# Cross attention and a routed mixture of experts in fp32: one scatter for every tile step, shared down products in plain fp32, and the normalisations on ScalarE

### What does this kernel compute?

```python
# B=4, L=256 rows, D=256; context 4 x 256 x 128; everything fp32
x = x + attend(layernorm(x), ctx, Wq, bq, Wk, bk)   # softmax((ctx Wq' + bq)(ctx Wk' + bk)') applied to the 256 columns
h = layernorm(x)                                    # 1024 tokens
scores = softmax(h @ gate_w.T)                      # 16 experts
weights, indices = top_k(scores, 4)
dense_w = zeros.at[token, indices].add(weights)
for e in range(16):                                 # inner width 176
    y += dense_w[:, e] * ((silu(h @ w1[e].T + b1[e]) * (h @ w3[e].T + b3[e])) @ w2[e].T + b2[e])
z = (silu(h @ sw1.T + sb1) * (h @ sw3.T + sb3)) @ sw2.T + sb2      # shared part, inner width 352
out = x + y + z
```

### Which lines change?

- **Results.** Before, a block had one scatter, 32 in all, and its result stayed in a ring of 20 slots. Now each of the 47 steps has its own scatter from a ring of four slots (`RING`). VectorE copies the whole product, and the rows that aren't the step's own get a goal beyond the bound, which the indirect DMA skips. A copy into a slot waits for the scatter of four steps before. Goals by step are made with one transpose and one small product (`turn_goal`, `pick_goal`, `goal_table`), and the tile steps on TensorE begin after them.
- **Gathers.** There are still 32, into 20 slots under the old condition. Before, 24 were issued ahead, and then gather `t + 24` and scatter `t` in turn. Now 14 are issued ahead, and then gather `j + 14` and scatter `j` in turn.
- **Shared part.** The down product takes fp32 operands as they are, so ScalarE's and GpSimd's splits of `h` and `sw2` are gone. The six steps go by token half and then chunk. All three weight chunks have their own buffers and are loaded ahead of the expert weights.
- **Normalisations.** ScalarE does them as scale and bias, where VectorE did them, and GpSimd makes the bias (`-mean * rstd`). Exponents of the logits are taken later.

```diff
+SKIP = 2 * CH * P
 RING = 4
 GROUP = 8
-RRING = 20
-GATHERS, SCATTERS = 8, 4
+BRING = 20
+GATHERS, AHEAD = 8, 14
...
             for c in range(SC):
-                at_least(sp, raw_free, c - 1)
-                sp.dma_start(raw[:, c % 2, :], wpack[c]).then_inc(raw_in[c % 2], 16)
-                if c == 1:
-                    for e in range(WRING):
-                        load_expert(e)
-                    for b in range(B):
-                        sp.wait_ge(xn2_ready, b + 1)
-                        sp.dma_start(rows[b * L:(b + 1) * L, :].rearrange("(t p) d -> p t d", p=P),
-                                     xn2[:, 2 * b:2 * b + 2, :]).then_inc(rows_out, 16)
-                    sp.wait_ge(attn_done, B)
-                    sp.dma_start(arena[0:IH, :], w2_in).then_inc(w2_in_s, 16)
+                sp.dma_start(raw[:, c, :], wpack[c]).then_inc(raw_in[c], 16)
+            for e in range(WRING):
+                load_expert(e)
+            for b in range(B):
+                sp.wait_ge(xn2_ready, b + 1)
+                sp.dma_start(rows[b * L:(b + 1) * L, :].rearrange("(t p) d -> p t d", p=P),
+                             xn2[:, 2 * b:2 * b + 2, :]).then_inc(rows_out, 16)
+            sp.wait_ge(attn_done, B)
+            sp.dma_start(arena[0:IH, :], w2_in).then_inc(w2_in_s, 16)
...
+                pool.wait_ge(done, b + 1)
+                pool.tensor_tensor(shift_[:, tiles], minus_mean[:, tiles], result_[:, tiles],
+                                   ALU.mult).then_inc(all_done, 1)
...
-            def low(i, slot):
-
-                pool.wait_ge(h_hi_ready, i + 1)
-                at_least(pool, down_done, i - 1)
-                pool.tensor_tensor(h_lo[:, slot, :], h[:, slot, :], h_hi[:, slot, :].bitcast(F32),
-                                   ALU.subtract).then_inc(h_lo_ready, 1)
-
-            split_low_up(0, 0)
-            split_low_down(0, 0)
+            split_low_up(0)
             for b in range(B):
-                inverse_std(b, mv2, veps2, rstd2, stat2_ready, eps2_ready, rstd2_ready)
-            split_low_up(1, 1)
-            split_low_down(1, 1)
-            low(0, 0)
-            low(1, 1)
-            split_low_up(2, 0)
-            low(2, 0)
-            split_low_down(2, 0)
+                second_std(b)
+            split_low_up(1)
+            split_low_up(2)
+
+            last_result = pool.to_reg(CH * P - 1)
 
             def gather(t):
 
                 at_least(pool, gathered[t % GATHERS], 16 * (t // GATHERS))
-                at_least(pool, t_xt, t - RRING + E if t >= RRING else 0)
-                pool.indirect_dma_start(out=blocks[:, t % RRING, :], out_offset=None, in_=rows[:, :],
+                at_least(pool, t_xt, t - BRING + E if t >= BRING else 0)
+                pool.indirect_dma_start(out=blocks[:, t % BRING, :], out_offset=None, in_=rows[:, :],
                                         in_offset=bass.IndirectOffsetOnAxis(ap=fetch_i[:, t:t + 1], axis=0)
                                         ).then_inc(gathered[t % GATHERS], 16)
 
-            def scatter(t):
-
-                at_least(pool, scattered[t % SCATTERS], 16 * (t // SCATTERS))
-                pool.wait_ge(t_result, min(t + E, TILES))
+            def scatter(j, slot):
+
+                pool.wait_ge(t_result, j + 1)
                 pool.indirect_dma_start(out=results[:, :],
-                                        out_offset=bass.IndirectOffsetOnAxis(ap=goal_i[:, t:t + 1], axis=0),
-                                        in_=result[:, t % RRING, :], in_offset=None).then_inc(scattered[t % SCATTERS], 16)
+                                        out_offset=bass.IndirectOffsetOnAxis(ap=goal_i[:, j:j + 1], axis=0),
+                                        in_=result[:, slot, :], in_offset=None, bounds_check=last_result,
+                                        oob_is_err=False).then_inc(scattered[slot], 16)
 
...
+            for t in range(AHEAD):
                 gather(t)
             pool.wait_ge(goal_ready, 1)
-            for t in range(BLOCKS):
-                if t + ahead < BLOCKS:
-                    gather(t + ahead)
-                scatter(t)
+
+            def tile(j, slot, par):
+                if j + AHEAD < BLOCKS:
+                    gather(j + AHEAD)
+                scatter(j, slot)
+
+            each_tile(tile)
...
+            def normalise(b, src, scale, bias_, dst, ready, done):
+                act.wait_ge(ready, b + 1)
+                for t in (2 * b, 2 * b + 1):
+                    ins = act.activation(dst[:, t, :], src[:, t, :], ACT.Identity, scale=scale[:, t:t + 1],
+                                         bias=bias_[:, t:t + 1])
+                ins.then_inc(done, 1)
...
+            def goal_table():
+
+                dve.wait_ge(goal_picked, 1)
+                link(dve.scalar_tensor_tensor(goal[:], bank[:, PICK, GOAL], -float(SKIP), mine[:], ALU.add, ALU.mult))
+                dve.tensor_scalar(goal_i[:], goal[:], float(SKIP), None, ALU.add).then_inc(goal_ready, 1)
...
 
                 dve.wait_ge(silu_ready, i + 1)
                 dve.wait_ge(h3_done, i + 1)
-                at_least(dve, h_lo_ready, i - 1)
-                dve.scalar_tensor_tensor(h[:, slot, :], bank[:, H3, :], bias[:, c_slot, 1:2], silu[:, slot, :],
+                at_least(dve, down_done, i - 1)
+                dve.scalar_tensor_tensor(h[:, slot, :], bank[:, H3, :], raw[:, i % SC, BIAS + 1:PACK], silu[:, slot, :],
                                          ALU.add, ALU.mult).then_inc(h_ready, 1)
 
             residual(0)
             residual(1)
...
             def copy_result(j, slot, par):
                 dve.wait_ge(t_down, j + 1)
-                at_least(dve, t_result, j)
-                link(dve.copy_predicated(merged[:], mine[:, j:j + 1].broadcast_to((P, D)), bank[:, DOWN + par, 0:D]))
-                home = dve.value_load(plan[0:1, 1, j:j + 1], min_val=0, max_val=RRING - 1)
-                if RRING <= j < RRING + BLOCKS:
-                    dve.wait_ge(scattered[(j - RRING) % SCATTERS], 16 * ((j - RRING) // SCATTERS + 1))
-                dve.tensor_copy(result[:, bass.ds(home, 1), :].rearrange("p a d -> p (a d)"), merged[:]).then_inc(t_result, 1)
+                if j >= RING:
+                    dve.wait_ge(scattered[slot], turn_of(j) - 16)
+                dve.tensor_copy(result[:, slot, :], bank[:, DOWN + par, 0:D]).then_inc(t_result, 1)
...
             def leave(i):
 
-                c, th = i // TH, i % TH
-                if th == 0:
-                    pe.wait_ge(down_ready, c + 1)
-                pe.wait_ge(h_lo_ready, i + 1)
+                th, c = i // SC, i % SC
+                pe.wait_ge(h_ready, i + 1)
                 for t in range(TT // TH):
                     cols = slice(t * P, (t + 1) * P)
-                    for n, (r, a) in enumerate(((h_hi, w_hi), (h_lo, w_hi), (h_hi, w_lo))):
-                        ins = pe.matmul(bank[:, th * KD + t // 2, t % 2 * D:(t % 2 + 1) * D], r[:, th, cols],
-                                        a[:, c % 2, W2:BIAS], start=c == 0 and n == 0 and t % 2 == 0,
-                                        stop=c == SC - 1 and n == 2, skip_group_check=True)
+                    ins = pe.matmul(bank[:, th * KD + t // 2, t % 2 * D:(t % 2 + 1) * D], h[:, i % 2, cols],
+                                    raw[:, c, W2:BIAS], start=c == 0 and t % 2 == 0, stop=c == SC - 1,
+                                    skip_group_check=True)
                 ins.then_inc(down_done, 1)
...
+            def pick_goal():
+
+                pe.wait_ge(goal_copied, 1)
+                pe.wait_ge(blocks_marked, 1)
+                pe.matmul(bank[:, PICK, GOAL], goal_t[:], of_block[:], start=True, stop=True).then_inc(goal_picked, 1)
...
+            pe.wait_ge(goal_ready, 1)
             turn_x(0, 0, 0)
             turn_x(1, 1, 1)
-            pe.wait_ge(owners_ready, 1)
             pe.wait_ge(w2_in_s, 16)
...
```

More of the change, by code:

```diff
@@ L77, in build @@
         bank = ctx.enter_context(nc.psum_tensor("bank", [P, 8, 512], F32))
-        H1, H3 = (4, 7, 4, 7, 4, 4), 5
+        H1, H3 = 4, 5
         CNT = 6
         INV = slice(256, 256 + 2 * BLOCKS)
+        PICK, GOAL_T, GOAL = 7, slice(0, P), slice(P, P + JW)
         SUMS = 6
@@ L106, in build @@
         rstd2 = sb("rstd2", [P, TT])
+        shift = sb("shift", [P, TT])
+        shift2 = sb("shift2", [P, TT])
+        minus_mean = sb("minus_mean", [P, TT])
         minus_half = sb("minus_half", [P, 2])
@@ L150, in build @@
         fetch_i = sb("fetch_i", [P, BLOCKS], I32)
-        goal_i = sb("goal_i", [P, BLOCKS], I32)
+        goal_f = sb("goal_f", [P, BLOCKS])
+        goal_t = sb("goal_t", [BLOCKS, P])
+        of_block = sb("of_block", [BLOCKS, JW])
+        goal = sb("goal", [P, JW])
+        goal_i = sb("goal_i", [P, JW], I32)
         edge = sb("edge", [P, 2, E])
@@ L165, in build @@
         above = sb("above", [P, JW])
[L166 to L173, removed]
+        mine = sb("mine", [P, JW])
```

(235 more changed lines are left out.)

37 lines of the change are left out of this document (12 added, 25 removed).

### What does the profiler show before the change?

One profiled execution on the slowest core, in us unless ns is written; L12 is line 12 of the kernel. 1 busy time (PEld: TensorE's weight loads), 2 busy tenths in 40 slices (PEclk: granted clock), 3 DMA queues, 4 the chain that ended last, 5 costly groups with the idle time before them and its releaser, 6 DMA issues.

```text
span 232.2 us, 4442 instructions
## 1 busy us (share of the span) xinstructions
PE 201.4 (87%) x1086; PEld 166.8 (72%) x1086; DVE 152.5 (66%) x461; ACT 89.0 (38%) x236; POOL 89.2 (38%) x103
## 2 busy tenths in 40 slices
PE   2967866999948898999999999989999999987685
PEld 1456744688837796777778999878899899866452
DVE  0599999579495677777775565756556556640385
ACT  0557433531321454555553333324334334329000
POOL 0156342031574887700003477753433443433000
PEclk9999999599797999999999999999999999996598
DMA  6930028656114578875613344543223322111996
GB/s 232 378 144 1 12 98 208 135 124 132 43 45 113 169 234 257 260 233 173 170 50 91 91 138 144 163 137 124 96 90 133 98 90 93 45 57 61 329 348 226
DMA packets 20826, 33.46 MB, mean 144 GB/s; under 512 B 2539, under 2 KB 15851, under 8 KB 20715
## 3 DMA queue, kind: packets, MB, share of 16 engines
q1 hardware_dynamic: 17443, 23.86, 34.1%
q0 software_dynamic: 3072, 8.39, 11.5%
q10 hardware_dynamic: 288, 0.93, 1.0%
HBM read 20.72 MB, written 6.29 MB: 116 GB/s over the span
## 4 chain that ended last, share of the span: by engine, by line
PE 62%; DVE 17%; issue 8%; DMA 6%; ACT 2%; DVEq 1%; POOL 1%; SPq 1%; POOLq 0%
PE bank L1136 21%; PE bank L1157 16%; PE bank L985 5%; PE bank L1146 4%; PE bank L1121 4%; DMA arena<-results 4%; PE bank L1128 3%; DMA ca<-const_a 2%; DVE arena L585 2%; PE bank L961 2%; PE bank L928 1%; DVE arena L611 1%; PE bank L1014 1%; PE bank L1198 1%; DVE stats L576 1%
## 5 line engine op out<-in xcount | busy, mean ns | idle before, releaser
L1136 PE MATMUL bank<-split,xg_hi 128*128 x188 | 48.0, 337 | 4.8 <-issue 3.9
L1157 PE MATMUL bank<-arena,e_ht 88*128 x188 | 48.5, 380 | 0.6 <-DVE spare L858 0.6
L377 POOL DMA_INDIRECT blocks<-rows,fetch_i x32 | 33.7, 1054 | 38.5 <-PE bank L1121 29.9
L385 POOL DMA_INDIRECT results<-spare,goal_i x32 | 31.3, 977 | 37.8 <-DVE spare L858 35.6
L858 DVE COPY spare<-merged 128x256 f32 x47 | 14.4, 307 | 37.7 <-DVE merged L854 36.6
L1136 PEld LDWEIGHTS bank<-split,xg_hi 128*128 128x128 f32 x188 | 31.8, 188 | 9.9 <-issue 8.8
L1157 PEld LDWEIGHTS bank<-arena,e_ht 88*128 88x128 f32 x188 | 31.9, 189 | 3.6 <-issue 1.0
L535 ACT ACTIVATE e_silu<-bank 128x176 f32<-128x176 f32 x47 | 14.9, 318 | 47.0 <-PE bank L1136 47.0
L1136 PE MATMUL bank<-split,xg_lo 128*128 x94 | 30.4, 323 | 0.0
L530 ACT CAST xg_hi<-bank 128x256 fp32r<-128x256 f32 x47 | 17.4, 373 | 23.8 <-PE bank L1121 21.7
L854 DVE COPY_PREDICATED merged<-mine,bank 128x256 f32<-128x256 int32 x47 | 20.9, 445 | 7.0 <-PE bank L1157 6.6
(11 more groups left out here) (148 smaller groups left out, 294.0 us busy)
## 6 DMA issues: line engine op xcount, KB each, us to landing
xg<-blocks SPq DMA_DIRECT2D x47, 128.0 KB
spare<-w_in SPq DMA_DIRECT2D x16, 352.0 KB, 3.6
arena<-results SPq DMA_DIRECT2D x8, 512.0 KB, 7.3
arena<-w_in SPq DMA_DIRECT2D x1, 2816.0 KB
spare<-wpack SPq DMA_DIRECT2D x3, 385.0 KB, 7.6
blocks<-xr SPq DMA_DIRECT2D x4, 256.0 KB, 6.4
rows<-blocks SPq DMA_DIRECT2D x4, 256.0 KB, 2.3
out_rows<-x SPq DMA_DIRECT2D x8, 128.0 KB, 4.1
```

The lines of the kernel that those rows point to most:

```text
L377: pool.indirect_dma_start(out=blocks[:, t % RRING, :], out_offset=None, in_=rows[:, :], in_offset=bass.IndirectOffsetOnAxis(ap=fetch_i[:, ...
L385: pool.indirect_dma_start(out=results[:, :], out_offset=bass.IndirectOffsetOnAxis(ap=goal_i[:, t:t + 1], axis=0), in_=result[:, t % RRING, ...
L1136: ins = pe.matmul(dst, a[:, par, half, :], split[:, bass.ds(e, 1), w, cols].rearrange("p a n -> p (a n)"), start=False, stop=half == KD - ...
L1157: ins = pe.matmul(dst, e_ht[:, par, half, :], w2[:, bass.ds(e, 1), half, :].rearrange("p a n -> p (a n)"), start=half == 0, stop=half == 1)
```

### What were the times without the change?

| | kernel before |
| --- | --- |
| median of three runs | 236.13 us |
| the profiled execution / its span | 233.99 us / 232.2 us |
| busy TensorE, VectorE, ScalarE, GpSimd | 201.4, 152.5, 89.0, 89.2 us |
| mean granted TensorE clock over the span | 0.946 |
| ScalarE idle before the split of the third shared chunk (starts at 60.00 us), ended by its DMA | 6.82 us |
| first up product of tile step 0, 3, 16, 46 starts at | 80.75, 88.85, 127.22, 202.63 us |
| last scatter starts / last load of results has landed | 210.92 / 225.05 us |
| VectorE per tile step: predicated merge, copy of the result, low part of the rows, spread | 0.45, 0.29, 0.42, 0.22 us |

### What did the forecast say?

Before, TensorE bounds tile steps from 16 on and VectorE earlier ones; after, a GpSimd, VectorE and TensorE wait loop binds gathers 20 to 31. 222 us with savings + 62 loop + 21 low clock = 305 us, range 282 to 325.

### Did it help?

New time over old: 1.337, so slower.

The changed kernel takes 316.12 us (median of 4 runs, 315.2 to 318.02) against 236.48 us for the kernel before in the same session: a ratio of 1.337, 95% interval 1.328 to 1.345. The profiled execution has a span of 313.4 us, against 232.2 us. GpSimd's gathers wait 99.2 us in total for TensorE, VectorE's copies wait 106.2 us for scatters, and TensorE waits 61.8 us for VectorE. These are not three costs but three views of one wait. TensorE's granted clock, a tenth per digit, is at 5 to 7 through the middle of the span.

A forecast was written before the change was run, and what follows sets the result against it.

The forecast's parts named there:

- The loop closes: Gathers 20 to 31 wait for TensorE's turns ahead of scatters those turns need: one round per step, 62 us more.
- A round of 7.7 us before the clock's share: From one turn to the next for gathers 20 to 31: 7.7 us instead of 2.5 us, twelve times.
- The part outside TensorE: In each round: 0.8 us to the gather, 1.25 to the scatter, 2.4 to its landing, 0.9 for VectorE.
- TensorE's own part: In each round, the rest of TensorE's step up to the next turn: about 2.3 us.
- The low clock costs 21 us: TensorE idles over 5 us per round, so its granted clock drops to about 0.53; counted as 21 us more.
- the full doubling: TensorE's 2.3 us nearly double in each round at the lower clock: up to 28 us more.
- Savings of 14 us elsewhere: Outside the loop: 6 us in early tile steps, 5 us before them, 3 us at the end; alone about 222 us.
- The early tile steps: Steps 3 to 16: VectorE loses the predicated merge, 2.95 us each falls to about 2.5 us, saving 6 us.
- The stretch behind the loop: At the kernel's end the short copy takes some 3 us off the last results.
- The front: Before the tile steps: third shared chunk no longer late, fp32 down product without splits; 5 us saved against a longer goals path.
- The other side: Gathers' wait met earlier, or slack keeps scatters ahead of copies: only savings remain, about 223 us; faster by over 1%: chance 0.12.

### Why was the prediction right, and which of its terms were off?

The forecast was 305 us (282 to 325), slower; measured were 316.1 us. The main cause is as forecast: GpSimd works in order, and a gather that waits for TensorE's turn (the transposes) of the rows of step j+9 stands ahead of scatter j. With four result slots TensorE can't turn step j+10 before that scatter has landed. Twelve gathers wait in this way, and each makes one tile step, a round from one turn to the next, take 10.29 us in place of 2.56 us (123.5 against 30.7 us between the turns of steps 15 and 27). With eight result slots in place of four and nothing else changed, the kernel took 220.4 us.

- **The loop closes.** Right. The forecast read it from the order of the queues alone, and the chain of the changed kernel has the same links in the same order. With the gathers issued 13 or 12 ahead in place of 14, the kernel took 251.1 and 226.8 us: a round then covers two or three steps.
- **A round of 7.7 us before the clock's share.** Too small: with TensorE kept busy through the waits by added products, so that the clock stayed up, it measured 8.43 us, and with the gathers issued 12 ahead and no added products 8.5 us. The part outside TensorE was put at 5.35 us and took 4.9 to 5.2 us. TensorE's own part was put at 2.3 us, taken from steps in full flow, and took 3.3 to 3.4 us. Counted alike, from the small up product to the end of the next turn, a step in flow takes 2.7 us. The rest is the restart: in flow the large up products start 0.24 us behind the small one (149.25 and 149.49 us in the kernel before), with the added products they start 0.74 to 0.87 us behind it. TensorE's own part is the mis-sized term. It makes the forecast's round 0.73 us too short, which is 9 us over twelve rounds. From the timeline of TensorE in the kernel before:

```profile
149.25 0.41 PE L1128 MATMUL bank<-btab,spread 128*128 128x352 f32 x1
149.49 0.56 PE L1136 MATMUL bank<-split,xg_hi 128*128 x2
...
151.61 0.38 PE L1121 MATMUL bank<-cb,xg 128*128 128x128 f32 x2
```

- **The low clock costs 21 us.** Right in size: 22.8 us came back when added products filled the wait. The forecast put the full doubling at 28 us and gave no row for taking 21 of them, so that the number came so close is in part luck. The clock fell to 0.53 behind the waits of about 5 us, as it had in the kernel before behind 4 us of idleness. The Trainium skill, "TensorE: Matmul & The Clock Gate", section "HAM oscillation — how this bites in real kernels", describes the same pattern: short bursts of products between waits for a DMA, each burst run slow. The trace agrees, with 0.54 and 0.53 in two bursts in a row; TensorE waits here for VectorE, which waits for the scatter.
- **Savings of 14 us elsewhere.** Measured 11.5 us in the spans, and 15.7 us in the medians once the loop was opened with eight slots. The early tile steps gave 5.6 us where 6 were forecast. The stretch behind the loop gave 4.7 us where 3 were: 2.3 us because its steps are 2.43 us apart and not 2.55, and 2.5 us behind the last turn. The front gave 1.2 us where 5 were. The third weight chunk did come in time, but the sort's table was read later than before, at 63.47 us and not 60.71. Its counts were there later, at 50.47 us and not 48.19. In the chain of the changed kernel a shared up product stands ahead of the last prefix sums on TensorE, and waits for the second chunk's split:

```profile
43.71 0.53 ACT split L411
...
44.30 1.12 POOL split L338
...
45.47 2.27 PE bank L968 x6
```

That this split is what took back the front's gain is argued from the chain, not shown by a run.
- **The other side, 223 us if the loop were not closed.** That time was right for the kernel without the loop: it takes 220.4 us. The condition was not met in the kernel as changed.

The forecast's terms add up to a loss of 69 us, and the spans differ by 81.2 us. The 12 us between them are two misses: the twelve rounds cost 92.8 us where 83 were forecast (9 us of it the length of the round, the rest the clock), and the savings fell short by 2.5 us.

### What carries over to other kernels?

When two kinds of transfers share an in-order queue, follow each wait at the head of the queue to the buffer that stands behind it, and count how many steps the consumer can still make before it needs that buffer. Here it could make one: with four slots TensorE got to the turn of step j+9 before it needed scatter j, and the gather ahead of that scatter waited for this very turn. Four more slots were worth 96 us. Such a loop makes a step take the length of one round divided by the steps that it covers, so one or two steps more already bring most of the loss back: 65 us with one and 89 us with two. Take the consumer's part of the round from a restart, not from full flow, and add the lower clock if the engine idles in each round.

### What did the runs show of the hardware?

- With a gap of 1.16 us in each round of 10 us, filled otherwise with products, the granted clock still fell to the lower level for part of each round (mean 0.84 over 124.0 to 134.0 us); with that gap closed and only gaps of 0.3 to 0.45 us left it stayed at 1.00 for 93 us. Behind the waits of about 5 us the burst was slow from its first product on.
- The clock also fell without a wait. In the kernel before, TensorE counts as busy throughout 56.60 to 60.40 us, with small bf16 products (128x64, 32 of them in 4.05 us), at 0.99; over 60.40 to 63.00 us, busy throughout too, the granted clock was 0.50. The changed kernel shows the same behind the same products (0.99 over 59.50 to 63.40 us, then 0.50 to 66.00 us). So a busy engine in the profile doesn't by itself say that the clock is up.
- Behind a wait, with the clock up, TensorE leaves 0.3 to 0.45 us between the small up product and the large ones that the profile puts to nothing ("issue"); in full flow the gap isn't there. The program loads the expert's number into a register at this place. Whether that load is the cause wasn't tried.
- An indirect scatter that skips part of its rows costs GpSimd as much as a full one: 984 ns in the median against 970 ns, with 2.4 us to the landing for both.
